# A decoder layer on one core: the next pair's turn and values, and the output's turn to tokens, placed ahead of the first self exponentials' scores

**Trace summary.** One profiled execution on the slowest core, in us unless ns is written; L12 is line 12 of the kernel. 1 busy time (PEld: TensorE's weight loads), 2 busy tenths in 40 slices (PEclk: granted clock), 3 DMA queues, 4 the chain that ended last, 5 costly groups with the idle time before them and its releaser, 6 DMA issues.

```text
span 389.2 us, 6657 instructions
## 1 busy us (share of the span) xinstructions
PE 318.9 (82%) x2535; PEld 202.6 (52%) x2535; DVE 239.3 (61%) x495; ACT 145.3 (37%) x234; POOL 102.4 (26%) x122
## 2 busy tenths in 40 slices
PE   2859787696679699799879798997774979979986
PEld 1735364552324366587424357873323647646875
DVE  5648346398656458677835676588366546542755
ACT  1122561343366424330467251315750233355221
POOL 5574323333120302272300301532001011200322
PEclk9986899998889979999999899999996889999999
DMA  7273714733665000365400002404000210000000
GB/s 227 53 164 85 187 35 85 206 146 88 175 160 163 3 2 0 106 195 155 118 5 2 3 2 100 137 11 110 3 2 2 72 39 3 3 29 3 0 15 14
DMA packets 30827, 28.27 MB, mean 73 GB/s; under 512 B 5932, under 2 KB 28172, under 8 KB 30668
## 3 DMA queue, kind: packets, MB, share of 16 engines
q1 hardware_dynamic: 28246, 26.83, 24.6%
q10 hardware_dynamic: 2550, 1.02, 1.1%
HBM read 13.63 MB, written 1.34 MB: 38 GB/s over the span
## 4 chain that ended last, share of the span: by engine, by line
PE 58%; DVE 15%; ACT 8%; issue 6%; DMA 6%; SPq 3%; POOL 2%; DVEq 0%; POOLq 0%
PE ps L958 15%; PE ps L992 7%; DVE max L1831 6%; PE ps L873 6%; ACT prob L1311 5%; PE ps L808 4%; PE ps L620 3%; PE ps L851 3%; DMA stack_q<-mT 2%; PE ps L660 2%; PE ps L705 2%; PE ps L688 2%; PE ps L738 2%; PE ps L664 2%; PE ps L692 1%
## 5 line engine op out<-in xcount | busy, mean ns | idle before, releaser
L1831 DVE TENSOR_REDUCE max<-ps 128x4 f32<-128x1024 f32 x64 | 77.1, 1219 | 34.1 <-PE ps L808 34.0
L1311 ACT ACTIVATE prob<-ps 128x1024 f32<-128x1024 f32 x64 | 63.8, 1026 | 49.9 <-PE ps L851 49.7
L958 PE MATMUL ps<-xn1T,w_sb 128*128 128x256 f32 (+1 forms) x360 | 73.4, 351 | 5.9 <-DVE u L1890 2.5
L958 PEld LDWEIGHTS ps<-xn1T,w_sb 128*128 128x128 f32 x360 | 59.7, 196 | 15.1 <-DVE u L1890 3.1
L1573 POOL TENSOR_TENSOR u_times_u<-u 128x256 f32<-128x256 f32 (+1 forms) x45 | 29.3, 652 | 96.6 <-DVE u L1890 58.7
L992 PE MATMUL ps<-w_sb,hT 128*128 128x256 f32 x144 | 39.8, 395 | 4.3 <-DVE hT L1899 4.3
L873 PE MATMUL ps<-prob,v 128*32 128x256 f32 x512 | 39.1, 393 | 4.2 <-ACT prob L1311 4.0
L1284 ACT ACTIVATE prob<-ps 128x512 f32<-128x512 f32 x32 | 19.0, 598 | 39.2 <-PE ps L692 39.1
L1769 DVE TENSOR_REDUCE max<-ps 128x4 f32<-128x512 f32 x32 | 21.5, 687 | 18.8 <-PE ps L664 18.8
L1347 ACT ACTIVATE tanh_u<-u 128x256 f32<-128x256 f32 (+1 forms) x45 | 16.5, 372 | 43.0 <-DVE u L1890 37.6
L1890 DVE TENSOR_TENSOR u<-ps,g_bc 128x512 f32<-128x512 f32 (+1 forms) x40 | 23.2, 579 | 13.3 <-PE ps L958 8.5
(11 more groups left out here) (142 smaller groups left out, 469.1 us busy)
## 6 DMA issues: line engine op xcount, KB each, us to landing
g_bc<-d_gates SPq DMA_DIRECT2D x12, 256.0 KB, 3.9
stack_q<-parts SPq DMA_DIRECT2D x18, 128.0 KB, 2.4
stack_1q<-parts SPq DMA_DIRECT2D x18, 128.0 KB, 2.6
stack_1k<-parts SPq DMA_DIRECT2D x18, 128.0 KB, 2.5
stack_k<-parts SPq DMA_DIRECT2D x15, 128.0 KB, 2.5
stack_0k<-parts SPq DMA_DIRECT2D x12, 128.0 KB, 3.0
stack_0q<-parts SPq DMA_DIRECT2D x12, 128.0 KB, 2.5
w_sb<-in_w SPq DMA_DIRECT2D x1, 1536.0 KB, 7.6
```

The source lines that it names most:

```text
L958: mm = pe.matmul(ps[:, banks_of(i, batches).up[n % 2], D * w + cols.start:D * w + cols.stop], w13_sb[:, e, k, w, :], xn3T[:, k, cols], sta ...
L1311: act.activation(prob[:, 2 * (u % 4):2 * (u % 4) + 2, :], ps[:, bank:bank + 2, :], ACT.Exp).then_inc(exp2, 1)
L1831: v.tensor_reduce(max2[:, a].rearrange("p t (j u) -> p j t u", j=2)[:, :, :, u], ps[:, bank:bank + 2, :].rearrange("p j (t s) -> p j t s", ...
```

**Starting point.**

| | us |
|---|---|
| median of 3 runs | 395.77 |
| lowest and highest run | 392.75, 396.52 |
| the profiled execution, whole | 391.06 |
| its span, first to last instruction | 389.2 |
| PE busy | 318.9 |
| VectorE busy | 239.3 |
| ScalarE busy | 145.3 |
| POOL busy | 102.4 |

**Computes.**

```python
x = x + self_attention(layernorm(x))        # 16 heads of 16, rotary, causal window of 64 here
x = x + cross_attention(layernorm(x), ctx)  # 16 heads of 8, projections of 256 tokens to 128 channels
x = x + experts(layernorm(x))               # top 2 of 8 experts (sigmoid gates) and a shared one
```

**Change tried.** Three calls move on PE and two on ScalarE; all instructions stay what they were.

On PE, in step 0 of the body's head, `self_exp_scores(j, 0)` moves behind `self_turn(s)` and `cross_by_token(f, 1)`, and `self_project_v(s)` moves from the end of step 1 to the place behind these two and ahead of those scores. The new order of step 0 is: two maxima's scores, turn, output to tokens, values' projection, first exponentials' scores. On ScalarE, `self_tokens(s)` moves ahead of the first exponential, and `self_values_copy(s)` from behind the third exponential to behind the first. In body 2, which has no next pair, only `cross_by_token(f, 1)` changes its place, to ahead of the first exponentials' scores.

```diff
@@ PE, body @@
                     if step == 0:
                         for u in LEAD[0]:
                             cross_max_scores(i, 0, u, u % 2)
-                    if has_self and step < 8:
-                        self_exp_scores(j, step, (MISC,))
                     if has_next and step == 0:
                         self_turn(s)
                     if has_experts and step == 0:
                         cross_by_token(f, 1)
+                    if has_next and step == 0:
+                        self_project_v(s)
+                    if has_self and step < 8:
+                        self_exp_scores(j, step, (MISC,))
                     if has_experts and step == 1:
                         cross_by_channel(f, 1)
                     if has_self and step > 0:
...
                     if step > 0:
                         for u in LEAD[step]:
                             cross_max_scores(i, 0, u, u % 2)
-                    if has_next and step == 1:
-                        self_project_v(s)
                     if has_next and step == 2:
                         self_project(s, 0)
@@ ACT, body @@
                 if has_experts:
                     cross_out(f, 1)
+                if has_next:
+                    self_tokens(s)
                 for c in range(8):
                     if has_self:
                         self_exponential(j, c, (MISC,))
                     if has_next and c == 0:
-                        self_tokens(s)
-                    if has_next and c == 2:
                         self_values_copy(s)
                     if has_self and c == 4:
                         self_out(j, 0)
```

**Outcome.** Run time went down by 0.68%.

The changed kernel takes 389.84 us (median of 13 runs, 387.77 to 392.61), the kernel before 393.85 in its 13 runs of the same measurement: a ratio of 0.9932 with a 95% interval of 0.9906 to 0.9958, so 2.7 us less (1.7 to 3.7). The ratio compares fast runs alone, which leaves out the slowest runs of the kernel before; the medians of all runs lie 4.0 us apart. The forecast was 4.2 us less. The direction holds; against the 2.7 the size was too large by about half. The change is under 1%, to which the prediction gave 0.49, against 0.47 for more than 1% faster.

The account below looks back on a forecast made before the run. TensorE bounds the kernel, waiting or at low clock at the middle bodies' heads. Body 1's 4.36 us less 0.2 gives 4.2, body 2 adds 0; off the 395.77 median that makes 391.6 us, range 388.5 to 395.4.

Parts of the forecast that it names:

- the sum up to the third scores: Body 1's head: ten terms sum to 6.54 us from 130.85, so third scores start at 137.39, 4.36 us earlier.
- The split: Body 1: of the 4.2 us gain, 2.5 from the low clock and 1.7 from the filled wait.
- The filled wait: Body 1's head: 2.69 us row DMA wait and some tenths of stalls, less 0.39 and 0.68; gain 1.7 us.
- The clock's part: Body 1: projection 1.77, turn to channels 0.32, values 0.23, maximum's scores 0.22 us lost at low clock; 2.5 us.
- The second rival: Most timed executions don't fall to the low clock in body 1; only 1.7 us won, 394.1; chance 0.10.
- The clock holds in body 1: Body 1's head: granted clock stays 1.00 from 131 to 150, after 0.39 us bare, transposes and dense projection.
- the first rival: The clock falls in body 1 anyway, costing 3.2 us; 1.0 us faster, 394.8; chance 0.17.
- The third: Slower: a 9.76 us low stretch starting with body 1's moved projection costs up to 4.9 us; 396.5; chance 0.06.
- VectorE's third maximum is next: Body 1: its reading is what is late next, ending at 141.4 where PE wants it at 142.8; 1.4 us spare.
- Body 2, "saves nothing": Body 2's head: output's turn moves into the DMA wait, leaving the ScalarE round bare; 0 us gain.
- My bounds of ± 1.7: Body 2's clock: 1.7 us won if it no longer falls, 1.7 lost if low for 6.74 us.
- The base: Median of three timed runs, 395.77 us, from which the 4.2 us gain was taken.

Follow-up runs that it names:

- e5: e4 with the turn to channels moved ahead of the second exponentials' scores in both bodies; ratio to the kernel before 0.9896.
- e6: e5 plus fifteen unread matmuls in the wait at the ending's head and eighteen in the prologue's; ratio to the kernel before 0.9773.
- l2: Further profile of the kernel before, nothing edited; body 1 83.98 us, body 2's head 24.23 us.
- e7: Kernel before with only both turns and the turned tokens' copy moved, values' projection and copy left in place; profile only, body 1 81.99 us.
- l3: Further profile of the changed kernel, nothing edited; body 1 81.13 us, body 2's head 23.99 us.
- l4: Further profile of the changed kernel, nothing edited; body 1 81.08 us, body 2's head 25.17 us.
- e2: Kernel before with only body 2's output turn to tokens moved ahead of the scores, body 1 as before; ratio to the kernel before 0.9984.
- e3: Kernel before with eleven unread matmuls filling the row DMA's wait at the head of both bodies; ratio to the kernel before 0.9984.
- e1: Changed kernel with body 2's output turn to tokens put back behind the scores, body 1 as changed; ratio to the kernel before 0.9937.
- e4: Changed kernel with seven unread matmuls in what is left of body 2's wait; ratio to the kernel before 0.9888.

**Why the prediction was right or wrong, point by point.**

- *Body 1, the sum up to the third scores.* Right to 0.1 us: 137.29 against 137.39, but in part by luck, since single terms are off by up to 0.17 and cancel. The turn began 0.10 late (131.34 where I had 131.24) and the projection 0.16 late (132.64 for 132.48); against that, the first scores add 0.45 where I had 0.62, and the turn to channels 0.23 where I had 0.37.
- *The split.* The filled wait was put at 1.7; the two profiles at the high clock give 82.73 − 81.07 = 1.66. The clock's part was put at 2.5, and this is the step that failed: "the low clock gave" 2.5 in all took one execution's stretch of 6.8 us as the usual one. It is worth 85.29 − 82.73 = 2.56 in that execution, but 0.94 to 1.25 in the other three, where the stretch is 3.4 us. Averaged, 1.5. The second rival (no fall in most executions) was wrong in kind, since all four old heads that were profiled without a filling fell, but it pointed at the right weakness: one profile is one draw of the clock.
- *The clock holds in body 1.* Right: five of five profiles in the table, and e5 and e6 as well, so the first rival did not occur. The third did not either; its stretch of 9.76 us was read a little short (it lasts from 25.6 to 35.8). The row that spoke for a high clock, a wait of 1.86 us without a fall, was one draw too: l2 has the same wait of 1.86 up to 68.50, and there the clock falls at 69.5:

```profile
69.50:76.30 6.80, 5.84 (x27) 0.50 0.74 208
```

- *VectorE's third maximum is next.* Right: it starts at 139.83 (forecast 140.2) and holds nothing up.
- *Body 2, "saves nothing".* The zero was about right as a mean (23.90 and 24.05) and wrong in its reason. Two effects hide in it: 0.98 us through VectorE at the high clock, for which the prediction had no term, since it followed PE alone there (in the profile of before the head was partly at the low clock); and a low stretch of anything from none to 10.25 us, in either order. My bounds of ± 1.7 were too tight on the low side: at 10.25 us body 2's head takes 25.15, 2.0 more than in the profile of before and 3.3 more than at the high clock. In the execution profiled after, that ate half of body 1's gain.
- *The base.* Much of the runs' spread comes from the prologue and the ending, which the change does not touch: body 1 begins up to 3.8 us earlier or later between profiles, and the ending took 0.83 more in the profile after. The median of three runs that the forecast started from, 395.77, was 1.9 above the median of 13. That base was too high and the gain too large; the two errors pull the forecast time in opposite ways, so its nearness to 389.84 is partly luck and says little about the gain.

Whether transposes keep the clock up stays open. In e7's body 1 PE did nothing but eight transposes between 133.53 and 136.19, 2.66 us, and the clock did not fall, against four falls of four behind the empty wait of the same length. In body 2, with four transposes in the wait, it fell in four of five (after, l3, l4 and e7, but not e2), as it did in four of four with the wait empty. The Trainium skill ("TensorE: Matmul & The Clock Gate", Part 4: PE-mode transpose) says that a transpose "doesn't count as PE-busy the same way". Body 2 fits that, e7's body 1 does not, and one profile does not settle it.

**What to carry to other kernels.**

Work that is ready belongs into a DMA's wait, and its gain can be summed from the chain's rows to a few tenths of a microsecond; what the clock adds can not be taken from one profile, since the same wait led to 3.4, 6.8 or 10.25 us at half speed. Price the clock by a version of the old kernel whose wait is filled with dummy matmuls, profile each several times, and hold the profiles against the timed runs: e3's profile promised 2.6 us, its runs gave 0.6. Where a moved step feeds another engine, follow that engine at the high clock too: a slow PE hides what it will wait for.

**What was not expected of the hardware.**

- The same instructions take up to 3.8 us more or less ahead of any edit: body 1's head begins at 130.02 in one profile and at 133.85 in another. The low stretches ahead of it add up to 23.9 us in the first and 30.7 in the second, but they do not explain it: with 17.1 us the head begins at 130.03 (after), with 30.7 at 131.32 (l4).
- A low stretch can cost nothing. The changed kernel has one from 154.0 to 157.4, in the middle of body 1, and takes 81.06 us there, l3 has one as well and takes 81.13; e1 and l4 have none at that place and take 81.00 and 81.08. The experts' gates are stored 0.2 us later into the body than in e4 (27.16 against 26.94), but their loading starts no later (28.90 against 28.96).
- In e3, behind body 2's head, the experts' gates came late by 0.9 us for no cause that I found in the program: SP issued their loading 2.25 us after their store, in each of the other twelve profiles 1.3. It is seen in that one profile, whose stretch from body 2's head to the ending is longer by as much; whether e3's timed runs had it too is not known.
